# Reordering the opening of a two-layer conv, mixing and routed feed-forward kernel on one Trainium2 core

**Trace summary.** How to read it: one execution, slowest core, us unless ns; L and a number is a source line. 1 busy time by engine, 2 the same in 40 slices (tenths; PEclk the granted TensorE clock), 3 DMA queues, 4 the chain that set the end, 5 groups by cost and what they waited for, 6 DMA issues and landing times.

```text
span 364.6 us, 8411 instructions
## 1 busy us (share of the span) xinstructions
PE 358.1 (98%) x2779; PEld 344.7 (95%) x2779; DVE 221.7 (61%) x855; ACT 126.5 (35%) x368; POOL 175.2 (48%) x138
## 2 busy tenths in 40 slices
PE   8989999999999999999999999999999999999996
PEld 5679999999999999999999999999999999999995
DVE  3787556664765666566556656664665665466555
ACT  2645223332442333243234323333332333333331
POOL 4587543554445255345525525543552544455440
PEclk9999999999999999999999999999999999999999
DMA  7977431232333033233213233321333332011101
GB/s 270 345 231 174 174 116 58 91 113 86 115 115 115 31 113 109 92 115 115 94 49 108 95 113 115 115 70 57 105 113 115 115 103 73 6 54 58 59 29 58
DMA packets 20030, 39.07 MB, mean 107 GB/s; under 512 B 6000, under 2 KB 6672, under 8 KB 20016
## 3 DMA queue, kind: packets, MB, share of 16 engines
q1 hardware_dynamic: 20016, 38.90, 32.5%
HBM read 29.97 MB, written 8.91 MB: 107 GB/s over the span
## 4 chain that ended last, share of the span: by engine, by line
PE 91%; POOL 4%; issue 3%; DVE 0%; ACT 0%; DVEq 0%; POOLq 0%; ACTq 0%
PE ps_out L380 36%; PE ps_out L394 23%; PE ps_out L417 12%; PE ps_conv L318 7%; PE ps_mix L431 7%; PE ps_out L403 2%; PE ps_out L438 1%; PE ps_out L348 1%; POOL k_sums L963 1%; POOL xb L932 1%; POOL yT L926 1%; POOL k_sum L969 1%; PE ps_conv L442 1%; POOL x1b L979 0%; POOL x1b L944 0%
## 5 line engine op out<-in xcount | busy, mean ns | idle before, releaser
L380 PE MATMUL ps_out<-wa,yT 128*128 128x392 f32 x756 | 152.3, 349 | 1.9 <-issue 1.1
L380 PEld LDWEIGHTS ps_out<-wa,yT 128*128 128x128 f32 x756 | 130.3, 188 | 5.8 <-issue 3.7
L394 PE MATMUL ps_out<-wb,yT 128*128 128x256 f32 x756 | 100.8, 283 | 0.0
L394 PEld LDWEIGHTS ps_out<-wb,yT 128*128 128x128 f32 x756 | 94.9, 191 | 0.0
L926 POOL TENSOR_TENSOR yT<-y_raw,yT 128x512 fp32r<-128x512 f32 x31 | 40.9, 1318 | 106.5 <-ACT yT L547 106.5
L937 POOL TENSOR_TENSOR base_bias<-passed,bias 128x512 f32<-128x512 f32 x31 | 40.0, 1289 | 61.1 <-ACT passed L594 61.1
L547 ACT ACTIVATE hwT<-ps_out 128x128 fp32r<-128x128 f32 x60 | 16.6, 277 | 124.8 <-PE ps_out L403 124.8
L417 PE MATMUL ps_out<-lb_w,hwT 128*128 128x256 f32 x384 | 59.2, 289 | 0.4 <-ACT hwT L547 0.4
L417 PEld LDWEIGHTS ps_out<-lb_w,hwT 128*128 128x128 f32 x384 | 52.1, 189 | 0.8 <-ACT hwT L547 0.6
L932 POOL TENSOR_TENSOR xb<-x_tok,bias 128x512 f32<-128x512 f32 x32 | 41.1, 1286 | 2.4 <-DMA x_tok<-in_x_tok 2.4
L678 DVE TENSOR_TENSOR hwT<-ps_out,hwT 128x128 fp32r<-128x128 f32 x60 | 17.2, 287 | 34.2 <-ACT hwT L547 34.2
(11 more groups left out here) (89 smaller groups left out, 295.8 us busy)
## 6 DMA issues: line engine op xcount, KB each, us to landing
x_win<-in_x_win SPq DMA_DIRECT2D x32, 512.0 KB, 3.5
x_tok<-in_x_tok SPq DMA_DIRECT2D x32, 256.0 KB, 2.6
out<-res SPq DMA_DIRECT2D x31, 256.0 KB, 2.1
wa_raw<-in_wa SPq DMA_DIRECT2D x2, 784.0 KB, 7.4
wb_raw<-in_wb SPq DMA_DIRECT2D x2, 512.0 KB, 8.8
lb_raw<-in_lb SPq DMA_DIRECT2D x2, 256.0 KB, 5.5
bias<-in_bias SPq DMA_DIRECT2D x2, 256.0 KB, 5.5
scratch<-mix_nat SPq DMA_DIRECT2D x1, 512.0 KB, 3.2
```

The costliest lines, as they stand in the source:

```text
L380: last = mm(out_banks(y, t)[:, 0, 0:AR + DH], features(y, t, dp)[:, k, :], wa[y][:, wp, k, :], start=(n == 0 and k == 0), stop=(n == len(S ...
L394: last = mm(out_banks(y, t)[:, 1, OUT], features(y, t, dp)[:, k, :], wb[y][:, wp, k, :], start=(n == 0 and k == 0), stop=False, skip_group ...
```

**Starting point.**

| what | before |
|---|---|
| median of three runs (lowest to highest) | 365.58 us (365.51 to 366.63) |
| the profiled execution's own time | 367.32 us |
| its span in the trace | 364.6 us |
| PE busy | 358.1 us (98%) |
| DVE busy | 221.7 us (61%) |
| POOL busy | 175.2 us (48%) |
| ACT busy | 126.5 us (35%) |
| DMA, share of 16 engines' span | 32.5% |

**Task.**

```python
def ffn(z, W_base, b_base, W_router, A, B):            # T = 128*32 tokens of 512
    base = z @ W_base.T + b_base
    w = one_hot_weights(softmax(top_2(z @ W_router.T)))  # T x 8
    h = einsum('td,erd->ter', z, A)                     # rank 16
    return base + einsum('ter,te,eor->to', h, w, B) * 2.0

# layer 0: grouped convolution along the 512 (9 taps, 4 groups), bias from cond_128
x = x + ffn(conv1d(x, L0_cond_weight, groups=4, padding=4)
            + (cond_128 @ L0_cond_c_weight.T)[:, :, None] + fside_S_0[None, :, None], **L0)
# layer 1: a 32x32 mixing matrix for each sample, a blend of 8 kernels by a small MLP
att = softmax(mlp(cond_128))
agg_w, agg_b = einsum('bk,koi->boi', att, weight), att @ bias_k
x = x + ffn(einsum('boi,bih->boh', agg_w, x) + agg_b[:, :, None], **L1)
```

**Patch.** Convolutions of tiles 2 and 3 move to earlier places in TensorE's order; two matmuls on zeros ahead of the first convolution and one later go; one step of the first product of tile 0 moves ahead of the MLP's last product. VectorE takes tile 2's `conv_out` and tile 1's `gate` earlier, GpSimd takes `form_x1b` ahead of `low_y` in the step of tile 2. On SyncE's queue x of tile 2 goes ahead of layer 1's weights, x of tile 3 behind them, tile 1's tokens forward; tile 1's mixing rows come straight from SBUF like tile 0's, and the rows of the others are issued later, behind x of tiles 5 and 6 and the tokens of tile 2.

```diff
--- before.py
+++ after.py
@@ -176,7 +176,7 @@
         mixk_mm, mixb_ready, mix_zero = sem("mixk_mm"), sem("mixb_ready"), sem("mix_zero")
         k_summed, sums_mm, sums_ready = sem("k_summed"), sem("sums_mm"), sem("sums_ready")
         mix_nat_ready, mix_stored, mix_loaded = sem("mix_nat_ready"), sem("mix_stored"), sem("mix_loaded")
-        mix_first = sem("mix_first")
+        mix_first = [sem("mix_first0"), sem("mix_first1")]
 
         names = ["xb", "conv", "y0", "yt", "x1", "x1b", "mix", "passed", "bb", "out"]
         s = {n: sem("s_" + n) for n in names}
@@ -262,26 +262,26 @@
             sp.dma_start(wb_raw[0][:, :, :], d["wb0"]).then_inc(l_wb[0], 16)
             load_tok(0)
             sp.dma_start(bias[0][:, :], d["bias0"]).then_inc(l_bias[0], 16)
+            load_x_opening(2)
             sp.dma_start(wa_raw[1][:, :, :], d["wa1"]).then_inc(l_wa[1], 16)
             sp.dma_start(wb_raw[1][:, :, :], d["wb1"]).then_inc(l_wb[1], 16)
-            load_x_opening(2)
+            load_x_opening(3)
 
 
             sp.wait_ge(mix_zero, 1)
             sp.wait_ge(mix_nat_ready, 2)
-            for n in range(SPT):
-                sp.dma_start(mix[n * C:(n + 1) * C, n, :],
-                             mix_nat[n:n + 1, :].rearrange("p (i o) -> p i o", o=C)).then_inc(mix_first, 16)
+            def mix_rows(t):
+                for j in range(SPT):
+                    n = t * SPT + j
+                    sp.dma_start(mix[j * C:(j + 1) * C, n, :],
+                                 mix_nat[n:n + 1, :].rearrange("p (i o) -> p i o", o=C)).then_inc(mix_first[t], 16)
+            mix_rows(0)
             sp.dma_start(d["scratch"], mix_nat[:, :]).then_inc(mix_stored, 16)
             sp.dma_start(bias[1][:, :], d["bias1"]).then_inc(l_bias[1], 16)
+            load_tok(1)
+            mix_rows(1)
             sp.dma_start(lb_raw[1][:, :], d["lb1"]).then_inc(l_lb[1], 16)
-            load_x_opening(3)
-            load_tok(1)
             load_x_opening(4)
-            sp.wait_ge(mix_stored, 16)
-            for j in range(SPT):
-                sp.dma_start(mix[j * C:(j + 1) * C, SPT + j::SPT, :],
-                             d["scratch"][SPT + j::SPT, :].rearrange("t (i o) -> i t o", o=C)).then_inc(mix_loaded, 16)
 
             def store(t, result=res):
                 sp.wait_ge(s["out"], t + 1)
@@ -293,9 +293,13 @@
                     store(t - 2)
                 if has(5):
                     load_x(t + 5, (slot + 5) % UNROLL)
-            load_tok(2)
             for t in range(LOOP_FROM + 2, LOOP_FROM + 4):
                 load_x(t, t % UNROLL)
+            load_tok(2)
+            sp.wait_ge(mix_stored, 16)
+            for j in range(SPT):
+                sp.dma_start(mix[j * C:(j + 1) * C, 2 * SPT + j::SPT, :],
+                             d["scratch"][2 * SPT + j::SPT, :].rearrange("t (i o) -> i t o", o=C)).then_inc(mix_loaded, 16)
             stages(sp, step)
             store(LAST - 2)
             store(LAST - 1)
@@ -426,7 +430,7 @@
                 need(pe, s["yl"][1], t)
                 pe.wait_ge(s["x1"], t + 1)
                 if isinstance(t, int) and t < 2:
-                    pe.wait_ge(mix_first if t == 0 else mix_loaded, 16 * SPT)
+                    pe.wait_ge(mix_first[t], 16 * SPT)
                 for k in range(KT):
                     last = mm(ps_mix[:, k * P:(k + 1) * P], x1[:, k * P:(k + 1) * P], mixing(t), start=True, stop=True)
                 last.then_inc(s["mix"], 1)
@@ -447,7 +451,6 @@
             for g in range(GROUPS):
                 last = biases_product(g)
             last.then_inc(cb_mm, 1)
-            keep_busy(2)
 
             def kernel_scores():
                 pe.wait_ge(mlp_act, 2)
@@ -486,12 +489,13 @@
                     b_product(1, t - 2)
                 second_product(0, t)
                 if isinstance(t, int) and t == 2:
-                    conv(3)
                     conv(4, of=1)
                 elif has(2) and slot == 0:
                     conv_three(t + 2)
                 first_product(1, t - 1, before_low=lambda: turn_hw(0, t))
                 b_product(0, t)
+                if isinstance(t, int) and t == 2:
+                    pe.wait_ge(mix_loaded, 16 * SPT)
                 second_product(1, t - 1)
 
             conv(0)
@@ -500,9 +504,10 @@
             keep_busy(2)
             pe.wait_ge(mlp_act, 1)
             mm(ps_opening[:, N:2 * N], w1_sb, hid[:, 0, :], start=True, stop=True).then_inc(mlp_mm, 1)
-            keep_busy(2)
+            keep_busy(1)
+            first_product_0(range(0, 1))
             kernel_scores()
-            first_product_0(range(0, KT))
+            first_product_0(range(1, KT))
             turn_probabilities()
             conv(1)
             mixing_biases()
@@ -513,12 +518,13 @@
             turn_hw(0, 0)
             second_product_0(range(2, KT))
             b_product(0, 0)
+            conv(2)
 
             first_product(0, 1)
             second_product(0, 1)
-            conv(2)
             mix_product(0)
             turn_hw(0, 1)
+            conv(3)
             first_product(1, 0, before_low=column_sums_product)
             b_product(0, 1)
             second_product(1, 0)
@@ -883,11 +889,11 @@
             low_wb(0)
             middle(0)
 
+            conv_out(2, 2)
             low_wa_part(1, FIRST_KS, 1)
             choose(0, 1)
+            gate(0, 1)
             low_wa_part(1, LAST_KS, 2)
-            gate(0, 1)
-            conv_out(2, 2)
             turned1(0)
             turned_hw(0, 1)
             low_wb(1)
@@ -946,8 +952,12 @@
             def step(t, slot, has):
                 form_base_bias(t - 1)
                 form_xb(t)
-                low_y(t + 1, (slot + 1) % UNROLL)
-                form_x1b(t - 1)
+                if isinstance(t, int) and t == 2:
+                    form_x1b(t - 1)
+                    low_y(t + 1, (slot + 1) % UNROLL)
+                else:
+                    low_y(t + 1, (slot + 1) % UNROLL)
+                    form_x1b(t - 1)
 
             g.memset(mix[:, :, :], 0.0).then_inc(mix_zero, 1)
             g.memset(ones[:, :], 1.0).then_inc(ones_ready, 1)
```

**Effect.** Run time stayed within half a per cent, down by 0.44%.

The changed kernel took 364.98 us in the median of ten runs (363.42 to 366.98) against 366.21 us before in the same comparison (365.51 to 367.05, ten runs). The ratio is 0.9956 with an interval of 0.9938 to 0.9974: a gain of 1.6 us (0.95 to 2.3 us, the interval times 366.21); the two medians lie 1.2 us apart. The profiled execution took 364.81 us, its span is 362.3 us, 2.3 us less than before.

A forecast was written before the change was run, and what follows sets the result against it. TensorE was taken to bound the kernel, so opening savings reach the end whole. Terms 1.0, 0.6, 0.5 and 0.2 us sum to 2.3 us, less about 0.3 us for new waits: 363.6 us, range 362.5 to 365.0.

The forecast's parts named there:

- Filling the holes: Before tile 1's and layer 1's first products: convolutions of tiles 2 and 3 fill TensorE's idle stretches, saving about 1.0 and 0.6 us.
- new small waits: Deduction of about 0.3 us, since VectorE's second part of layer 1's low weights now comes after the gate.
- The tokens: Tile 1's tokens issued earlier: the chain through GpSimd to x1 runs ahead and lets the other savings through, 0.2 us.
- The opening: First convolution starts earlier without two matmuls on zeros (0.85 us); the MLP's chain through ScalarE and VectorE limits: 0.5 us.
- The way to the other side: Mixing rows queue behind tile 2's late tokens, land near 44 us; TensorE waits 3 us or more: about 367 us; slower 0.07.

**Why the prediction came out right in its total, and wrong in its shares.**

**The main cause.** Behind the opening TensorE is busy without a gap, so only time of TensorE in the first 45 us could be won. The change fills two holes of 1.09 and 0.61 us with convolutions that had to run anyway, and at the same time brings forward, by an earlier transfer of tile 1's tokens, the GpSimd sums on which tile 1's x1 waits. From tile 0's B product to tile 3's first product TensorE took 26.70 us before and 24.75 us after: 1.95 us, which the rest of the kernel carries to the end unchanged (2.24 us ahead at 48 us, 2.29 us at 306 us, in the two traces compared). With both parts undone the stretch took 26.54 us, with the convolutions alone back 26.19, with the tokens alone late 26.18. So in these runs the early tokens alone saved 0.35 us and the early convolutions alone 0.36 us, and the two together 1.79 us. The 0.36 us is a low figure, since the tokens were later in that run than with both undone (GpSimd's sum 11.74 against 11.21 us after tile 0's B product); at equal lateness it would be about 0.9 us, an estimate. Even so the whole is more than the two parts singly.

**Filling the holes (predicted 1.0 and 0.6 us).** Right. The holes closed, and with the convolutions put back they reappeared at 1.1 and 0.6 us, at a cost of 1.44 us in the stretch. For new small waits 0.3 us had been deducted, because the second part of layer 1's low weights now comes after the gate. No wait for these weights is seen. What is new is a wait for the gated features themselves, ahead of tile 3's convolution: 0.32 us of the weight load, 0.14 us between TensorE's matmuls (24.39 to 24.53 us).

**The tokens (predicted 0.2 us).** The mechanism was named rightly, "lets the other savings through", but its price was taken from the 0.19 us that TensorE's weight loads waited for tile 1's x1. That wait was short only because TensorE itself came late, by the two holes. With the tokens late in the otherwise changed kernel that wait grew to 1.43 us, the matmuls' own to 1.23 us, and 1.4 us of the stretch were lost. In that run the tokens stood behind tile 1's mixing rows and x of tile 4, and GpSimd's sum began 11.74 us after tile 0's B product, against 11.03 us before the change; with 11.03 us some 0.7 us would have been lost, an estimate. This is the step of the sum that failed in its size: not 0.2 us beside the other terms, but 0.7 to 1.4 us.

**GpSimd's order (no price given).** From tile 1's first product of layer 1 to tile 3's first product of layer 0 TensorE took 4.87 us before and 4.52 us after. It stayed at 4.52 us with the convolutions back, and also with GpSimd's `form_x1b` and `low_y` in their old order. So either part alone saves these 0.35 us, and the sum had no term for them.

**The opening (predicted 0.5 us).** Probably overestimated, and not secured. Two matmuls on zeros of 0.85 us went. Over six traces of this opening tile 0's B product started 0.08 us earlier on the mean than in the one trace before, from 0.64 us earlier to 0.61 us later. The two late ones ran on another chip than at least three of the others, and the chip of the trace before is not recorded; the other four are 0.36 us earlier on the mean. In these four the MLP's second product started 0.27 to 0.84 us earlier than before, and then about 0.2 us were given back. From there to the B product it took 9.22 to 9.24 us against 9.02 before, because one step of tile 0's first product was put ahead of the MLP's last product: with that product first again it took 9.02 us. The start varies since the first convolution now meets the landing of its x directly (waits of 0 to 1.16 us), and since its matmuls are slow in the two late runs (421 ns in the median instead of 273), for a cause that stays open.

**The total.** Predicted were 2.0 us, measured 1.6 us in the first comparison and 1.9 us in a second one. The 1.95 us of the stretch and 0.08 to 0.36 us of the opening make 2.0 to 2.3 us, within the second interval (0.9 to 2.9 us) and at the upper end of the first (0.95 to 2.3 us). The holes with the tokens gave 1.95 us, where 1.5 us were left after the 0.3 us deducted for new waits, and the opening gave less than its 0.5 us. The two errors cancelled in part, and that is luck. The time itself, 364.98 us, lies just under the upper end of the predicted range (362.5 to 365.0 us, 363.6 us in the middle), also because the kernel before took 366.21 us in this comparison and not the 365.58 us from which the forecast was taken.

**The way to the other side (mixing rows landing late, 3 us of waiting).** It didn't happen. The tokens of tile 2 were no longer late, so the rows were issued from 27.99 us on and in 4.85 us instead of 7.98; TensorE passed the new wait at 40.86 us without idling.

**What to carry to other kernels.**

A wait of 0.2 us doesn't mean that what is waited for costs 0.2 us: it is the difference of two chains that arrive almost together, and shortening one exposes the other in full. Before pricing a filled hole, follow each later wait of the same engine back and ask how long it becomes once the engine arrives earlier. Here the chain stood in the trace before: x1 hung on GpSimd, and GpSimd on tokens for which it waited 2.38 us. When two parts of a change each look small alone, undo them one at a time and together: parallel limits show as parts that add up to less than the whole. And when a part is undone, check that what it delays comes back as late as before, and not later.

**What the runs showed of the hardware that was not expected.**

GpSimd and VectorE slow each other here. In the changed kernel GpSimd's `base_bias` took 2.29 us while VectorE split weights beside it (1.51 us, from 27.17); with the tokens late the two did not meet and took 1.28 and 1.21 us. GpSimd ended 1.16 us after VectorE's instruction did (29.84 against 28.68 us), close to its whole time alone. VectorE's instruction in turn ended 1.08 us after GpSimd's sum before that (27.60 us), near its own 1.21 us. The Trainium skill, "SBUF — State Buffer", section "SBUF: two separate sides", states that a VectorE instruction with two SBUF inputs and a GpSimd one that reads SBUF share a port pair by an exclusive lock, so that the loser stops until the other ends; these numbers agree. It cost nothing, since x1 was not held by it.

The span ended 1.8 us after the issue of the last store in one trace of the changed kernel and 3.2 us after it in the other (360.52 to 362.3 us, 360.27 to 363.5 us). This and the differing start of the opening each move a run by over 1.2 us, more than half of the gain, which is a reason to compare stretches inside the trace and not spans.
